# One set of X1 replicas made by 32-row tiles, 2048-element products, and X0 turned by one matmul

**Profiler page.** One profiled execution on the slowest core, in us unless ns is written; L12 is line 12 of the kernel. 1 busy time (PEld: TensorE's weight loads), 2 busy tenths in 40 slices (PEclk: granted clock), 3 DMA queues, 4 the chain that ended last, 5 costly groups with the idle time before them and its releaser, 6 DMA issues.

```text
span 230.9 us, 4403 instructions
## 1 busy us (share of the span) xinstructions
PE 202.0 (87%) x1778; PEld 133.9 (58%) x1778; DVE 149.0 (65%) x153; ACT 70.5 (31%) x227; POOL 99.7 (43%) x100
## 2 busy tenths in 40 slices
PE   0007978589998999999999999999999999988996
PEld 0006966256665666666667666666666666745541
DVE  1004564787949979696978869696969696800112
ACT  2001134013342334242425162433424242532120
POOL 3777778777778777777777600000000000000000
PEclk9999999979999999999999999999999999999999
DMA  5266686777799699799998986739900000000000
GB/s 135 59 155 162 141 175 150 164 170 142 181 240 210 135 235 222 148 244 245 276 240 187 215 185 137 199 85 237 281 4 0 3 0 0 3 1 3 0 0 0
DMA packets 23671, 31.01 MB, mean 134 GB/s; under 512 B 16002, under 2 KB 18562, under 8 KB 23651
## 3 DMA queue, kind: packets, MB, share of 16 engines
q1 hardware_dynamic: 17266, 29.54, 53.2%
q0 software_dynamic: 3072, 0.79, 3.3%
q10 hardware_dynamic: 3312, 0.39, 1.3%
HBM read 29.14 MB, written 1.57 MB: 133 GB/s over the span
## 4 chain that ended last, share of the span: by engine, by line
PE 73%; DMA 14%; issue 4%; DVE 4%; ACT 3%; POOL 1%; SPq 0%; ACTq 0%; DVEq 0%
PE x_ps L303 33%; PE ring L290 12%; DMA ax<-x_rows 8%; PE x_ps L278 8%; PE ps L315 5%; PE ps L335 5%; DMA x_rows<-emb 4%; PE x_ps L402 3%; PE x_ps L385 2%; ACT bd L458 2%; PE ps L322 2%; DVE z L208 2%; PE ring L342 2%; PE ring L396 2%; DVE z L195 1%
## 5 line engine op out<-in xcount | busy, mean ns | idle before, releaser
L208 DVE TENSOR_TENSOR z<-ring,ax 128x1024 f32<-128x1024 f32 (+1 forms) x102 | 111.9, 1155 | 33.2 <-PE ring L290 31.3
L181 POOL DMA_INDIRECT emb<-table,idx_sb x96 | 99.5, 1036 | 31.9 <-issue 29.0
L303 PE MATMUL x_ps<-z,w_sb 128*64 128x256 f32 (+1 forms) x816 | 92.7, 377 | 1.1 <-DVE z L208 1.0
L303 PEld LDWEIGHTS x_ps<-z,w_sb 128*64 128x64 f32 x816 | 56.0, 140 | 31.5 <-issue 8.8
L278 PE MATMUL x_ps<-z,w_sb 128*64 128x256 f32 (+1 forms) x204 | 25.9, 393 | 21.7 <-DVE z L195 21.7
L417 ACT ACTIVATE x_sb<-x_ps 128x256 f32<-128x256 f32 (+1 forms) x34 | 12.8, 375 | 98.2 <-PE x_ps L278 50.2
L195 DVE TENSOR_TENSOR z<-ax,rx 128x1536 f32<-128x1536 f32 (+1 forms) x17 | 28.2, 1661 | 19.4 <-DMA ax<-x_rows 13.3
L290 PE MATMUL ring<-x_sb,sel_sb 64*128 64x256 f32 (+1 forms) x272 | 37.0, 396 | 2.3 <-ACT x_sb L417 2.3
L458 ACT ACTIVATE bd<-ps,mask_sb 128x96 f32<-128x96 f32 (+1 forms) x136 | 34.2, 450 | 0.0
L278 PEld LDWEIGHTS x_ps<-z,w_sb 128*64 128x64 f32 x204 | 14.9, 147 | 29.5 <-issue 19.2
L290 PEld LDWEIGHTS ring<-x_sb,sel_sb 64*128 64x128 f32 x272 | 23.5, 194 | 12.1 <-issue 5.4
(11 more groups left out here) (28 smaller groups left out, 39.3 us busy)
## 6 DMA issues: line engine op xcount, KB each, us to landing
rx<-x_rows SPq DMA_DIRECT2D x15, 768.0 KB, 7.0
ax<-x_rows SPq DMA_DIRECT2D x15, 768.0 KB
emb<-table,idx_sb POOLq DMA_INDIRECT x96, 4.9
w_sb<-w SPq DMA_DIRECT2D x2, 384.0 KB, 4.9
rx<-x_rows SPq DMA_DIRECT2D x2, 384.0 KB, 4.2
ax<-x_rows SPq DMA_DIRECT2D x2, 384.0 KB
x0c<-x_rows SPq DMA_DIRECT2D x15, 48.0 KB
x_rows<-emb SPq DMA_DIRECT2D x12, 48.0 KB, 4.9
```

The costliest lines, as they stand in the source:

```text
L181: nc.gpsimd.indirect_dma_start(out=emb[:, g, :], out_offset=None, in_=table[:, :], in_offset=bass.IndirectOffsetOnAxis(ap=idx_sb[:, g:g + ...
L208: nc.vector.tensor_tensor(z2[:, u % 2, jj, i, 0:2 * n * D].rearrange("p (e s n) -> p e s n", e=2, s=2), ring[:, 2 * jj:2 * jj + 2, 0:n * D ...
L303: mm = nc.tensor.matmul(x2_ps[s * H:(s + 1) * H, 0:ns], w1_sb[:, i, 2 * jj + e], z2[:, u % 2, jj, i, at], start=(jj == 0 and i == 0 and e ...
```

**Old kernel.**

| what | before |
|---|---|
| device time, median of 3 | 234.5 us |
| profiled execution: device time, span | 233.08 us, 230.9 us |
| TensorE matmuls busy | 202.0 us (87%) |
| VectorE busy | 149.0 us (65%) |
| ScalarE busy | 70.5 us (31%) |
| GpSimd busy | 99.7 us (43%) |
| granted TensorE clock, mean | 0.993 of full speed |
| VectorE, sum of X1, one of 256 elements | 396 ns mean |
| a load of `rx`, 768 KB, issue to landing | 7.0 us median |

**Computes.**

```python
B, F, D = 512, 24, 16
e = stack([tbl_f[ids[:, f]] for f in range(24)], axis=1)      # X0: B x F x D
def cin(X0, Ws):
    Xk, outs = X0, []
    for W in Ws:                                              # 24*24x64, 24*64x64, 24*64x64
        Wr = W.reshape(F, Xk.shape[1], 64)
        Xk = einsum('bfd,bhd,fho->bod', X0, Xk, Wr)
        outs.append(Xk.sum(axis=2))
    return concatenate(outs, axis=1)
h = concatenate([cin(e, (W0, W1, W2)), dense_ctx], axis=1)
h = maximum(h @ W_top1 + b_top1, 0)
h = maximum(h @ W_top2 + b_top2, 0)
y = h @ W_top3
```

**Patch.** X1 is replicated once per unit into all four banks, by eight matmuls in four tiles of 32 rows (the bank is the tile, the half of the bank is jj), and VectorE makes three products of 2048 elements per unit instead of six of 1024. The next unit's replicas wait for the last product of this one. X0 is sorted by three small copies into 96 partitions, zeroed once, and turned by one matmul against the identity instead of three. From unit 6 on main1 and layer 1 run further ahead, and the last third of main2 with the copies of X2 is moved into the next unit's step. ScalarE also stores unit 5. The loads are written as pieces, but with every entry of PIECES at 1 they stay whole.

```diff
-ACT_STORES = {0: 2, 1: 3, 2: 4}
+ACT_STORES = {0: 2, 1: 3, 2: 4, 3: 5}
+SWITCH = 5
+PIECES = [1] * 17
...
-        x0i = sb("x0i", [U * 4, I, GB, D])
+        x0i = sb("x0i", [I * 32, GB, D])
-        z2 = sb("z2", [128, 2, 2, I, 2 * NU])
+        z2 = sb("z2", [128, 2, I, J * NU])
...
-            def layer2(u, jj):
+            def layer2(u, i):
                 n = SIZES[u]
-                dve.wait_ge(rep_done, 2 * u + jj + 1)
-                if jj == 0 and u >= 2:
-                    dve.wait_ge(l2_done, u - 1)
-                for i in range(I):
...
+                if i == 0:
+                    dve.wait_ge(rep_done, u + 1)
+                    if u >= 2:
+                        dve.wait_ge(l2_done, u - 1)
+                left = ax[:, u % AXB, 0:n * I * D].rearrange("p (b i d) -> p i b d", i=I, d=D)[:, i]
+                left = left.rearrange("p (a b) d -> p a b d", a=1).to_broadcast([128, J, n, D])
+                right = ring[:].rearrange("p (s h) (j n) -> p (h j) s n", s=2, j=2)
+                nc.vector.tensor_tensor(
+                    z2[:, u % 2, i, 0:J * n * D].rearrange("p (j s n) -> p j s n", j=J, s=2),
+                    right[:, :, :, 0:n // 2 * D], left, ALU.mult).then_inc(z2_done, 1)
...
                 layer2(u, 0)
-                if LATE <= u < LAST:
+                layer2(u, 1)
+                if LATE <= u <= SWITCH:
                     layer1(u + 1)
...
-                layer2(u, 1)
+                layer2(u, 2)
                 if u < LATE:
                     layer1(u + 1)
+                if SWITCH <= u < LAST - 1:
+                    layer1(u + 2)
...
-            def replicate(u, jj):
+            def replicate(u):
                 ns = SIZES[u] // 2 * D
                 pe.wait_ge(x1_copied, u + 1)
                 if u >= 1:
-                    pe.wait_ge(z2_done, products(u - 1, jj, I - 1))
-                for e in range(2):
...
+                    pe.wait_ge(z2_done, products(u - 1, I - 1))
+                for jj in range(2):
+                    for t in range(4):
+                        at = slice(t * 32, (t + 1) * 32)
+                        mm = nc.tensor.matmul(ring[:, t, jj * NS:jj * NS + ns], sel_sb[at, jj], x1_sb[at, u % 2, 0:ns],
+                                              start=True, stop=True)
+                mm.then_inc(rep_done, 1)
...
-                for i in range(I):
-                    mm = nc.tensor.matmul(ps6[:, 256 + i * 32:256 + i * 32 + q * U], x0i[0:q * U, i].rearrange("p b d -> p (b d)"),
-                                          eye_sb[0:q * U, 0:q * U], start=True, stop=True)
+                mm = nc.tensor.matmul(ps6[:, 256:256 + I * 32], x0i[:].rearrange("p b d -> p (b d)"),
+                                      eye_sb[0:I * 32, 0:I * 32], start=True, stop=True)
...
-            for u in range(LAST):
+            for u in range(UNITS):
+                if u > LATE:
+                    main2(u - 1, 2)
+                if SWITCH < u < LAST:
+                    main1(u + 1)
+                if u > LATE:
+                    x2_by_column(u - 1, u)
                 main2(u, 0)
-                if u >= LATE:
+                if u >= 1:
+                    outer_sums(u - 1)
+                main2(u, 1)
+                if LATE <= u <= SWITCH:
                     main1(u + 1)
...
                 x0_by_column(u)
-                x2_by_column(u)
                 if u < LATE:
+                    main2(u, 2)
+                    x2_by_column(u, u)
                     main1(u + 1)
...
+                if u < LAST:
+                    replicate(u + 1)
+            main2(LAST, 2)
...
-                copy(x0i[0:q * U], x0c[0:q * U, u % XCB].rearrange("p b i d -> p i b d")).then_inc(x0_sorted, 1)
+                for i in range(I):
+                    cp = copy(x0i[i * 32:i * 32 + q * U], x0c[0:q * U, u % XCB, :, i])
+                cp.then_inc(x0_sorted, 1)
...
+                if u > LATE:
+                    x2_copy(u - 1)
+                if SWITCH < u < LAST:
                     x1_copy(u + 1)
+                if u > LATE:
+                    x2t_copy(u - 1)
+                x0_sort(u)
                 if u >= 1:
                     g_copy(u - 1)
-                x0_sort(u)
-                x2_copy(u)
-                x2t_copy(u)
+                if LATE <= u <= SWITCH:
+                    x1_copy(u + 1)
+                if u < LATE:
+                    x2_copy(u)
+                    x2t_copy(u)
+                    x1_copy(u + 1)
                 bd_build(u)
-                if u < LATE:
-                    x1_copy(u + 1)
+            x2_copy(LAST)
+            x2t_copy(LAST)
             g_copy(LAST)
```

More of the change, by code:

```diff
@@ L36, in dlrm_tower, with products, landed @@
     ALU, ACT, AX = mybir.AluOpType, mybir.ActivationFunctionType, mybir.AxisListType
-    def products(u, jj, i):
-        return 6 * u + 3 * jj + i + 1
+    def products(u, i):
+        return I * u + i + 1
+    def landed(u, buffers):
+        return 16 * sum(PIECES[w] for w in range(u % buffers, u + 1, buffers))
     with ExitStack() as ctx:
@@ L64, in dlrm_tower @@
         bt2_sb = sb("bt2_sb", [128, Q2])
-        sel_sb = sb("sel_sb", [128, J, 128])
+        sel_sb = sb("sel_sb", [128, 2, 128])
         eye_sb = sb("eye_sb", [128, 128])
@@ L83, in dlrm_tower @@
         in_b = sb("in_b", [H + D, B])
-        h1 = z2[:, 0, 0, 0:2].rearrange("p i n -> p (i n)").rearrange("p (q b) -> p q b", q=Q1)
-        h2 = z2[:, 0, 0, 2].rearrange("p (q b) -> p q b", q=Q2)
+        h1 = z2[:, 0, 0].rearrange("p (q b) -> p q b", q=Q1)
+        h2 = z2[:, 0, 1, 0:Q2 * B].rearrange("p (q b) -> p q b", q=Q2)
         y_sb = sb("y_sb", [1, B])
@@ L104, in dlrm_tower @@
         rep_done, z2_done, l2_done, x2_copied = sem("rep_done"), sem("z2_done"), sem("l2_done"), sem("x2_copied")
-        x0_sorted, x0_turned, x2_turned, x2t_copied, bd_done = (
-            sem("x0_sorted"), sem("x0_turned"), sem("x2_turned"), sem("x2t_copied"), sem("bd_done"))
+        x0i_zeroed, x0_sorted, x0_turned, x2_turned, x2t_copied, bd_done = (
+            sem("x0i_zeroed"), sem("x0_sorted"), sem("x0_turned"), sem("x2_turned"), sem("x2t_copied"), sem("bd_done"))
         g_done, g_copied = sem("g_done"), sem("g_copied")
@@ L139, in load @@
                     sp.wait_ge(z1_done, u - RXB + 1)
-                src = rows.rearrange("v (a n) -> v a n", a=1).to_broadcast([V, U, m])
-                sp.dma_start(rx[:, u % RXB, 0:m], src).then_inc(rx_in[u % RXB], 16)
+                piece = m // PIECES[u]
+                parts = [slice(k * piece, (k + 1) * piece) for k in range(PIECES[u])]
+                for at in parts:
+                    src = rows[:, at].rearrange("v (a n) -> v a n", a=1).to_broadcast([V, U, piece])
+                    sp.dma_start(rx[:, u % RXB, at], src).then_inc(rx_in[u % RXB], 16)
                 if u >= AXB:
-                    sp.wait_ge(z2_done, products(u - AXB, 1, I - 1))
-                src = rows[0:U].rearrange("(a u) n -> a u n", a=1).to_broadcast([V, U, m])
-                sp.dma_start(ax[:, u % AXB, 0:m], src).then_inc(ax_in[u % AXB], 16)
+                    sp.wait_ge(z2_done, products(u - AXB, I - 1))
+                for at in parts:
+                    src = rows[0:U, at].rearrange("(a u) n -> a u n", a=1).to_broadcast([V, U, piece])
+                    sp.dma_start(ax[:, u % AXB, at], src).then_inc(ax_in[u % AXB], 16)
                 if u >= XCB:
@@ L190, in layer1 @@
                 m = n * I * D
-                dve.wait_ge(rx_in[u % RXB], 16 * (u // RXB + 1))
-                dve.wait_ge(ax_in[u % AXB], 16 * (u // AXB + 1))
+                dve.wait_ge(rx_in[u % RXB], landed(u, RXB))
+                dve.wait_ge(ax_in[u % AXB], landed(u, AXB))
                 if u >= 2:
@@ L285, in replicate @@
                 if u >= 1:
-                    pe.wait_ge(z2_done, products(u - 1, jj, I - 1))
-                for e in range(2):
-                    for s in range(2):
[L289 to L297, removed]
-                for i in range(I):
[L299 to L306, removed]
@@ new lines, in replicate, with main2 @@
+                    pe.wait_ge(z2_done, products(u - 1, I - 1))
[5 more added lines that the diff above has]
+                mm.then_inc(rep_done, 1)
+            def main2(u, i):
+                ns = SIZES[u] // 2 * D
+                if i == 0 and u >= 1:
+                    pe.wait_ge(x2_copied, u)
+                pe.wait_ge(z2_done, products(u, i))
+                for j in range(J):
+                    for s in range(2):
+                        at = slice((2 * j + s) * ns, (2 * j + s + 1) * ns)
+                        mm = nc.tensor.matmul(x2_ps[s * H:(s + 1) * H, 0:ns], w1_sb[:, i, j], z2[:, u % 2, i, at],
+                                              start=(i == 0 and j == 0), stop=(i == I - 1 and j == J - 1))
+                if i == I - 1:
@@ L307, in main2 @@
                     mm.then_inc(l2_done, 1)
```

(53 more changed lines are left out.)

**Predicted.** The prediction took TensorE to bound the kernel from about 70 us to the end of the units, its period falling from 10.77 to about 9.2 us. It summed 234.5 - 17 + 2 - 2.5 = 217 us, range 212 to 223.

**Effect.** Faster: a run takes 6.5% less time than it did.

The kernel after takes 219.03 us (median of 10 runs) against 233.97 us before (median of 10 runs). The medians differ by 14.9 us. The ratio is 0.9354, with a 95% interval from 0.9317 to 0.9392, or 6.5% less; it is taken over the fast runs alone, and one of the ten runs after was slow. The prediction was 217 us with a range of 212 to 223.

A forecast was written before the change was run, and what follows sets the result against it.

The forecast's parts named there:

- Replication saves 1.06 us per unit: TensorE's period per unit: replication, there twice at 1.06 us, would stand there once, with two matmuls per tile as before.
- The fear that the four tiles would not overlap: Replication on TensorE: eight matmuls at 0.53 us each, 4.2 us per unit instead of 2.1, about 250 us; slower given 0.02.
- X0 by column saves 0.5 us: TensorE's period per unit: two instructions with 96 moving columns take about 0.3 us, where six took 0.78 us.
- VectorE is close behind but not the limit, and layer 1 covers replication: Late units: VectorE needs about 8.9 us against TensorE's 9.2; layer 1 of the unit after next (1.76 us) covers replication's 1.06.
- Eleven periods shorter by 1.55 us, and 2 us back because the load of unit 7 is late: From about 70 us, eleven shorter periods save 17 us; unit 7's layer 1, wanted at about 82 us, gives 2 us back.
- The end becomes 2.5 us shorter: End of the kernel: eight bd copies, 2.05 us after the last matrix is turned, run beside the last products; 2.5 us gained.

**Why the prediction was right, and where it was not.**

The kernel became faster because TensorE's work per unit, which alone sets the pace from main2 of unit 6 on (92 us), became shorter: the period of a unit fell from 10.77 to 9.33 us, and in both kernels the chain that ended last is TensorE work without a gap there. The main cause is that X1 is replicated by four tiles of 32 rows. With the replicas made in two tiles of 64 rows again, and all else as changed, replication took 1.93 us instead of 1.08, the period 10.18 us, and the kernel 227.43 us instead of 219.03.

**Replication saves 1.06 us per unit, as four tiles make eight matmuls in the time of four: right.** It stood in the period twice with 1.06 us and stands there once with 1.08. Of the 1.04 us, 0.85 are the tiles, by the run just named, and 0.19 go with doing it in one piece instead of two, which no run took apart. The Trainium skill, "TensorEngine Tiling (Array Packing)", Key Properties, says that different tiles can load weights and multiply in parallel; the traces agree, as the same 16 instructions take 1.08 us in four row tiles and 1.93 in two. The fear that the four tiles would not overlap, 250 us, did not come true.

**X0 by column saves 0.5 us: a little too much.** One matmul instead of three brought it from 0.78 to 0.39 us, where 0.3 us had been forecast. With the three matmuls put back alone the period grew by 0.26 us only, to 9.59 us, and the kernel took 222.83 us; the longer period explains 2.3 of the 3.8 us.

**VectorE is close behind but not the limit, and layer 1 covers replication: right in the late units, for more reasons than I gave.** VectorE waits 0.64 us per unit for replicas. Six products of 1024 elements instead of three of 2048 left the period at 9.32 us, so the longer products are worth nothing there; that kernel nevertheless took 221.56 us, because layer 1 of unit 7 began 1.8 us later and TensorE then ran at a granted clock of 0.57 from 92 to 96 us. Whether the shorter products caused this stays open. Without the work that runs a unit further ahead the period was 10.04 us and the kernel took 222.69 us, because TensorE then waited for ScalarE's copies of X1 and X2, which I had not counted.

**Eleven periods shorter by 1.55 us, and 2 us back because the load of unit 7 is late: this step failed.** Forecast were 17 - 2 = 15 us up to the end of the last contraction; the profiles show 11.8 us. The shorter period was to begin at about 70 us, but it begins with main2 of unit 6, at 92.06 us. From there nine periods are shorter by 1.44 us each, 12.9 us, and the last unit by 1.3 us: 14.2 us instead of 17. Against it, main2 of unit 6 began 2.4 us later than before (92.06 instead of 89.66 us).

That late start has two parts. First, with layer 1 and main1 running a unit further ahead, those of unit 7 stand in front of the products and of main2 of unit 6. The prediction had counted this order; the wait that it sized at 2 us measured 3.67 us. Without the work that runs further ahead main2 of unit 6 began at 88.21 us, 3.9 us earlier, but each later period was 0.71 us longer. Second, the issue times of the loads were taken from the kernel before, although the change also moves a store. Unit 5's store on ScalarE's queue puts the store of unit 6 behind the load of unit 5, and the load of unit 6 went out at 70.17 us instead of 63.08, close in front of that of unit 7 at 73.72 us. The forecast let the load of unit 7 land some 9 us after its issue; its layer 1 began 13.9 us after. With that store alone put back the two loads went out at 63.52 and 75.58 us, layer 1 of unit 7 began 10.2 us after the issue, and the kernel took 215.77 us instead of 219.03. That does not remove the whole delay: in its profile layer 1 of unit 7 still waited 2.79 us for its load (3.67 in the changed kernel), and only 1.8 us of the 3.3 can be followed.

What holds the load of unit 7 back after that are the gathers of unit 8. SyncE issues the store of unit 8 before the load of unit 7, and that store waits for its gathers. The waits of SyncE's queue from 62 to 76 us show the difference (total, times, longest), of the changed kernel and then of the one with the store of unit 5 put back:

```profile
SPq L150 <- DMA x_rows<-emb: 5.1, 1, 5.1
```

```profile
SPq L133 <- DMA emb<-table,idx_sb: 8.6, 1, 8.6
```

In the changed kernel the load of unit 6 waits for a store; with the store put back it is the store of unit 8 that waits for gathers, and the load of unit 7 goes out behind it at 75.58 us. There the last gather of unit 8 was issued at 66.20 us and its store went out at 74.09 us, 7.9 us later, while one gather was issued every 1.25 us. So the wait is for the landing and not only for the issue. That gathers which land sooner would save the rest was not tried.

**The end becomes 2.5 us shorter, because the last eight bd copies (2.05 us) run beside the last products: right in size, in part by luck.** It became 2.5 us shorter. The forecast gave no reason for the part above 2.05 us. With the last eight bd copies put back behind the turned X2 alone, the kernel took 221.66 us, but only 1.6 us of that can be seen at the end; the rest of the 2.5 us is X0 by column of the last unit, 0.78 us, which no longer stands behind the last contraction.

In sum, the predicted 217 us was 2 us too low: 17 - 2 + 2.5 = 17.5 us of gain forecast, 11.8 + 2.5 = 14.3 us seen in the profiles. The miss in the gain is larger than 2 us; the forecast started from 234.5 us, the median of three runs, and the median of ten is 233.97.

**What to carry to other kernels.**

Where TensorE's chain has no gap, look for matmuls that can be cut into 32-row tiles: here eight of them took 1.08 us in four tiles and 1.93 us in two. Here each of the four tiles wrote a bank of its own, so the two half sets of replicas became one. Plan what the consumer does while such a set is refilled: here layer 1 of a later unit hid it, and main1 of a later unit hid two copies as well. But work that runs ahead asks for its load a unit earlier, and where that load is late it holds up the unit that is due; here this cost 3.9 us once against 0.71 us saved in each later unit. Count a saving per unit only from the unit where the compute chain takes over from the data, and read the issue times of loads anew when any store changes its queue.

**What was not expected of the hardware.**

The granted clock fell after waits of TensorE in some of these kernels and not in others. With the shorter products TensorE was busy for 0.75 of the 4 us from 88 to 92 us, then the granted clock was 0.57 from 92 to 96 us, and 16 instructions of main2 took 2.84 us instead of 1.95. In the changed kernel, busy for 1.88 of the same 4 us, it stayed at 1.00. Earlier in the changed kernel it was 0.50 (1.2 GHz) from 44 to 48 us, and the same 16 instructions took 3.68 us. In the kernel with X0 turned by three matmuls TensorE was busy for 1.67 us from 88 to 92 us, and the clock was 0.84 in it and 0.73 in the next. The drop just before the late units cost the kernel with the shorter products 2.84 - 1.95 = 0.9 us on these 16 instructions. What the drop at 44 us cost no run shows.

Four row tiles instead of two made the replicating matmuls faster by 1.93 / 1.08 = 1.8 times, not by 2. The Trainium skill, "TensorE: Matmul & The Clock Gate", Measured speedup vs the span model, lists a measured speedup of 3.07 for four row tiles of 32 rows with 512 columns. No run here had only one tile at a time, so that figure is not tested here; the step from two tiles to four gave less than double.
